# Moving the softmax normalisation to GpSimd, and re-timing loads and small vector work around attention in a two-layer conditioned transformer kernel

### What is the reference?

```python
# layer 0: transformer block, 16 heads of 64, with modulation by the condition c
sh_msa, sc_msa, g_msa, sh_mlp, sc_mlp, g_mlp = split(silu(c) @ W_mod + b_mod, 6)
x = x + g_msa * (attention(layernorm(x) * (1 + sc_msa) + sh_msa, W_qkv) @ W_out + b_out)
x = x + g_mlp * (gelu((layernorm(x) * (1 + sc_mlp) + sh_mlp) @ W1 + b1) @ W2 + b2)
# layer 1: linear attention, 16 heads of 16
xn = layer_norm(x, norm_g, norm_b)
q = softmax(xn @ Wq + bq, over the head's 16); k = softmax(xn @ Wk + bk, over the tokens)
ctx = k^T v per head;  y = q @ ctx
h = silu(layer_norm(y, sn_g, sn_b) * (1 + scale) + shift) @ out_W + out_b
return x + gate * h
```

### Which lines change?

- GpSimd takes the normalisation (`OT = o_raw * rec`) of pairs 0 to 6, except pair 6's second half; it also takes the small operations that end the modulation.
- In pair 7, VectorE adds 9 of the 14 exponential blocks (before: 7), two of them of the first half.
- The bias on `xs` is added in four pieces at d = 2 to 5 of pair 0 rather than in one at d = 4.
- In pair 1 the load of the output weights is issued ahead of the loads of the next q, k and v weights.
- Three of the four value products of the next sample's first pairs move from beside the first MLP product into the linear attention.
- In the linear attention, the first half of the product with `cm` and its copies come ahead of the second transpose; the last bias and one softmax division come later on VectorE.

```diff
-BIAS_STEP = 4
-WO_STEP = 8
-STAT_STEPS = (1, 3)
+BIAS_STEPS = (2, 3, 4, 5)
+STAT_STEPS = (1, 4)
 LEAD_STEP = 6
-VECTOR_ADDS = 9
+VECTOR_ADDS = (6, 7) + tuple(range(TT + 1, STEPS))
...
-BESIDE_W1 = {2 * n + 1: item for n, item in enumerate(LEADING)}
+BESIDE_W1 = {2 * n + 1: ("proj", k) for n, k in enumerate((0, 1, 3, 2))}
+BESIDE_W1[9] = ("v", 0)
 BESIDE_W2 = NEXT_UNITS[:8]
 AFTER_W2 = NEXT_UNITS[8:]
+LATE_VALUES = [("v", 1), ("v", 2), ("v", 3)]
...
+POOL_PAIR = 2 * (TT - 1)
+POOL_ADDS = PAIRS * POOL_PAIR - len(VECTOR_ADDS)
+def additions(b, p, s):
+    if p == PAIRS - 1 and s in VECTOR_ADDS:
+        return True, b * len(VECTOR_ADDS) + VECTOR_ADDS.index(s) + 1
+    return False, b * POOL_ADDS + p * POOL_PAIR + s - s // TT
...
+                    if p == 1:
+                        sp.wait_ge(mod_done, MOD_OPS)
+                        sp.wait_ge(st_full, (b * PAIRS + p) * STEPS + 1 + ST_CREDIT)
+                        sp.dma_start(Wof[:, :, :], W_out.rearrange(rows, p=P)).then_inc(wo_ld, 16)
...
+            def modulation_rest():
+                pool.wait_ge(mod_step, 6)
...
+            def normalise(b, p, c):
+                g2 = (b * PAIRS + p) * 2 + c
+                pool.wait_ge(rec_done, g2 + 1)
+                pool.wait_ge(o_free, g2 + 1 + 1)
+                g_.tensor_tensor(OT[:, p, c * CH:(c + 1) * CH], o_raw[:, :], rec[:, :], ALU.mult).then_inc(norm_done, 1)
...
+                        if s == 0 and p > 0:
+                            normalise(b, p - 1, 0)
+                        if s == 0 and 1 < p < PAIRS - 1:
                             attention_rest(b, p - 2)
-                        if s == 10 and last:
-                            attention_rest(b, p - 1)
-                        if s == WO_STEP and 0 < p < 7:
+                        if last and s in (6, 10):
+                            attention_rest(b, PAIRS - 3 if s == 6 else PAIRS - 2)
+                        if s == TT and 0 < p < PAIRS - 1:
+                            normalise(b, p - 1, 1)
                             output_weights(b, p - 1)
+                        if s == TT and b == 0 and p == 0:
+                            modulation_rest()
...
-                        if last and s >= VECTOR_ADDS:
+                        if last and s in VECTOR_ADDS:
...
+                def add_bias_part(n):
+                    if n == 0:
+                        v.tensor_tensor(gbias[:, :, :], gates[:, b, 0:1, :], rowbias[:, 0:1, :], ALU.mult).then_inc(gbias_done, 1)
+                        for h in range(2):
+                            dve.wait_ge(x_ld[h], (b + 1) * 16)
+                        dve.wait_ge(gbias_done, 3 * b + 1)
+                    i = v.tensor_tensor(xs[:, 2 * n:2 * n + 2, :], xs[:, 2 * n:2 * n + 2, :],
+                                        gbias[:, :, :].to_broadcast([P, 2, D]), ALU.add)
+                    if n == 3:
+                        i.then_inc(bias_done, 1)
...
                     for d in range(STEP2):
                         max_unit(2 * d)
-                        if d == 0 and p > 0:
-                            normalise(b, p - 1, 0)
                         max_unit(2 * d + 1)
-                        if d == 3 and p > 0:
-                            if last:
+                        if last:
+                            if d == 3:
                                 over_sums(b, p - 1, 1)
                                 normalise(b, p - 1, 1)
-                            else:
-                                over_sums(b, p - 1, 1, 0)
-                        if d == 4 and p > 0 and not last:
-                            over_sums(b, p - 1, 1, 1)
-                            normalise(b, p - 1, 1)
-                        if d == 6 and not last:
-                            over_sums(b, p, 0, 0)
-                        if d == 6 and last:
-                            over_sums(b, p, 0)
-                            normalise(b, p, 0)
-                        if d == 7 and not last:
-                            over_sums(b, p, 0, 1)
+                                add_last(p, 6)
+                                add_last(p, 7)
+                            if d in STAT_STEPS:
+                                statistics_of_next(STAT_STEPS.index(d))
+                            if d == 4:
+                                add_last(p, 9)
+                            if d == 5:
+                                over_sums(b, p, 0)
+                                add_last(p, 10)
+                                add_last(p, 11)
+                                normalise(b, p, 0)
+                            if d == 6:
+                                add_last(p, 12)
+                                add_last(p, 13)
+                            if d == 7:
+                                attention_rest(b, 0)
+                                add_last(p, 14)
+                                add_last(p, 15)
+                            continue
+                        if d in (3, 4) and p > 0:
+                            over_sums(b, p - 1, 1, d - 3)
+                        if d in (6, 7):
+                            over_sums(b, p, 0, d - 6)
                         wanted = product_beside(p, d)
                         if wanted:
                             projection(b, wanted[0], 1 - par, wanted[1], RING[b, p, wanted[1]][0])
-                        if b == 0 and p == 0 and d == 3:
-                            modulation_rest()
-                        if p == 0 and d == BIAS_STEP:
-                            v.tensor_tensor(gbias[:, :, :], gates[:, b, 0:1, :], rowbias[:, 0:1, :], ALU.mult).then_inc(gbias_done, 1)
-                            for h in range(2):
-                                dve.wait_ge(x_ld[h], (b + 1) * 16)
-                            dve.wait_ge(gbias_done, 3 * b + 1)
-                            v.tensor_tensor(xs[:, :, :], xs[:, :, :], gbias[:, :, :].to_broadcast([P, TT, D]),
-                                            ALU.add).then_inc(bias_done, 1)
-                        if last:
-                            if d in STAT_STEPS:
-                                statistics_of_next(STAT_STEPS.index(d))
-                            for s in (2 * d, 2 * d + 1):
-                                if s >= VECTOR_ADDS:
-                                    add_last(p, s)
-                            if d == 7:
-                                attention_rest(b, 0)
+                        if p == 0 and d in BIAS_STEPS:
+                            add_bias_part(BIAS_STEPS.index(d))
...
-                over_sum(1, 4)
                 dve.wait_ge(krs_done, b + 1)
                 for h in range(KD):
                     dve.wait_ge(ctx_full, b * 2 + h + 1)
                     v.scalar_tensor_tensor(cm[:, h, :], ps[:, h, 0:P], krs[:, h:h + 1], blockdiag[:, :],
                                            ALU.mult, ALU.mult).then_inc(ctx_done, 1)
-                add_bias(b, 2, slice(0, TT))
+                over_sum(1, 4)
                 for h in range(2):
                     for t in range(4 * h, 4 * h + 4):
                         dve.wait_ge(ya_done, b * 8 + t + 1 + 2)
                         tile_statistics(Y, t)
                     statistics(b, 3, h)
+                    if h == 0:
+                        add_bias(b, 2, slice(0, TT))
                     scale_rows(b, 3, h, Y)
...
-                        if last:
-                            if d == 7:
-                                attention_lead(b, PAIRS - 1, slice(0, CH))
+                        if last and d == 6:
+                            act.wait_ge(fill_done, (b + 1) * PAIRS * STEPS)
+                            attention_lead(b, PAIRS - 1, slice(0, CH))
...
-                for t in range(TT):
-                    act.wait_ge(ya_full, b * 8 + t + 1)
-                    a.copy(Y[:, t, :], ps[:, 2 + t % 2, 0:D]).then_inc(ya_done, 1)
-                layer_norm(b, 3, ACT.Silu)
+                    beside(LATE_VALUES[c])
+                    for t in range(4 * c, 4 * c + 4):
+                        act.wait_ge(ya_full, b * 8 + t + 1)
+                        a.copy(Y[:, t, :], ps[:, 2 + t % 2, 0:D]).then_inc(ya_done, 1)
+                layer_norm(b, 3, ACT.Silu, [0])
+                beside(LATE_VALUES[2])
+                layer_norm(b, 3, ACT.Silu, [1])
...
-                pe.wait_ge(q_done, b * 2 + 1)
-                queries_transposed(0)
-                pe.wait_ge(q_done, b * 2 + 2)
-                pe.wait_ge(qt_done, b * 4 + 2)
-                queries_transposed(1)
-                pe.wait_ge(ctx_done, b * 2 + 2)
-                for t in range(TT):
-                    if t % 4 == 0:
-                        pe.wait_ge(qt_done, b * 4 + 2 * (t // 4) + 2)
-                    pe.wait_ge(ya_done, b * 8 + t + 1)
-                    for h in range(KD):
-                        i = mm(ps[:, 2 + t % 2, h * P:(h + 1) * P], QT[:, h, t * P:(t + 1) * P], cm[:, h, :], start=True, stop=True)
```

(97 more changed lines are left out.)

### What does the profiler show before the change?

How to read it: one execution, slowest core, us unless ns; L and a number is a source line. 1 busy time by engine, 2 the same in 40 slices (tenths; PEclk the granted TensorE clock), 3 DMA queues, 4 the chain that set the end, 5 groups by cost and what they waited for, 6 DMA issues and landing times. The chain is left out here.

```text
span 1154.8 us, 17676 instructions
## 1 busy us (share of the span) xinstructions
PE 1090.4 (94%) x6816; PEld 712.9 (62%) x6816; DVE 764.1 (66%) x1148; ACT 731.8 (63%) x862; POOL 638.0 (55%) x331
## 2 busy tenths in 40 slices
PE   6999989999999999899988998999999999989996
PEld 5655555555565553788776565655556565449985
DVE  4656656666766677765784656576766666767685
ACT  3176767767777679283245766776777777765443
POOL 2066588868777877000103675987777787811000
PEclk9999999999999999999999999999999999999999
DMA  5000010000000010201002001000000000020100
GB/s 160 19 1 10 12 45 10 1 10 10 10 2 11 10 47 2 81 1 46 1 1 83 10 1 47 10 11 1 19 1 10 11 1 1 1 74 10 38 1 37
DMA packets 27362, 24.61 MB, mean 21 GB/s; under 512 B 6416, under 2 KB 24720, under 8 KB 27280
## 3 DMA queue, kind: packets, MB, share of 16 engines
q1 hardware_dynamic: 27280, 23.49, 6.7%
HBM read 21.38 MB, written 2.10 MB: 20 GB/s over the span
## 5 line engine op out<-in xcount | busy, mean ns | idle before, releaser
L566 POOL TENSOR_TENSOR acc<-acc,pb 128x1024 f32<-128x1024 f32 x180 | 439.8, 2443 | 97.3 <-ACT pb L1122 81.2
L721 DVE TENSOR_REDUCE mpart<-ps 128x1 f32<-128x512 f32 x512 | 328.7, 684 | 202.7 <-PE ps L1295 200.5
L1122 ACT ACTIVATE pb<-ps 128x1024 f32<-128x1024 f32 x256 | 258.7, 1022 | 154.9 <-PE ps L1325 141.3
L1295 PE MATMUL ps<-pt 64*128 64x512 f32 x1536 | 236.6, 413 | 19.5 <-DVE mpart L721 19.5
L1346 PE MATMUL ps<-pb,vn 128*64 128x512 f32 x1024 | 247.5, 605 | 1.2 <-ACT o_raw L1098 1.2
L1084 ACT COPY ps<-mb 128x1024 f32<-128x1024 f32 x222 | 225.8, 1017 | 17.9 <-ACT pb L1122 0.4
L1295 PEld LDWEIGHTS ps<-pt 64*128 64x128 f32 x1536 | 134.7, 186 | 143.7 <-issue 96.7
L1325 PE MATMUL ps<-pt 64*128 64x512 f32 x1536 | 203.0, 394 | 9.5 <-ACT ps L1084 9.2
L1325 PEld LDWEIGHTS ps<-pt 64*128 64x128 f32 x1536 | 143.2, 185 | 54.5 <-ACT ps L1084 20.1
L1346 PEld LDWEIGHTS ps<-pb,vn 128*64 128x64 f32 x1024 | 62.5, 136 | 114.7 <-issue 87.0
L480 POOL TENSOR_SCALAR veps<-mv 128x4 f32<-128x4 f32 x16 | 3.2, 197 | 228.3 <-DVE mv L651 228.1
(11 more groups left out here) (159 smaller groups left out, 1623.2 us busy)
## 6 DMA issues: line engine op xcount, KB each, us to landing
wraw<-in_L_cond_W_qkv_dram SPq DMA_DIRECT2D x32, 128.0 KB, 2.2
xs<-in_x_dram SPq DMA_DIRECT2D x4, 512.0 KB, 4.5
wvraw<-in_L_cond_W_qkv_dram SPq DMA_DIRECT2D x16, 128.0 KB, 2.2
Wof<-in_L_cond_W_out_dram SPq DMA_DIRECT2D x2, 1024.0 KB, 5.4
W1s<-in_L_cond_W_dram SPq DMA_DIRECT2D x2, 1024.0 KB, 4.9
W2s<-in_L_cond_W_dram SPq DMA_DIRECT2D x2, 1024.0 KB, 7.2
out_dram<-xs SPq DMA_DIRECT2D x4, 512.0 KB, 2.6
Wm<-in_L_cond_W_mod_dram SPq DMA_DIRECT2D x2, 512.0 KB, 5.7
```

The costliest lines, as they stand in the source:

```text
L566: g_.tensor_tensor(acc[:, c, :, :], other, pb[:, s % 4, :, :], ALU.add).then_inc(presum_done, 1)
L721: v.tensor_reduce(mpart[:, h * TPC + t, kc:kc + 1], ring[bank], AX.X, ALU.max).then_inc(ring_free[bank], 1)
L1122: a.activation(pb[:, s % 4, :, :], st[s % 2], ACT.Exp, scale=DH ** -0.5).then_inc(exp_done, 1)
L1295: i = mm(ring[banks[h]], q[par][hs, qs], k[par][hs, ks], start=(q is qh and k is kh), stop=q is ql)
```

### How fast was the old version?

| | before |
|---|---|
| median of 3 runs | 1160.73 us |
| profiled execution: its time, its span | 1156.77 us, 1154.8 us |
| TensorE matmul busy | 1090.4 us (94%) |
| VectorE busy | 764.1 us (66%) |
| ScalarE busy | 731.8 us (63%) |
| GpSimd busy | 638.0 us (55%) |
| mean granted TensorE clock | 0.991 |

### What was predicted before the run?

The prediction took TensorE to bound the kernel, busy 98.6 of 100 us in the middle pairs. Gains of 7, 3, 3, 3 and 4 us summed to 20 us, less 5 us for GpSimd: 1145 us, range 1134 to 1156.

### Did it help?

Change in run time: -3.2%.

The changed kernel takes 1123.25 us (median of 4 runs, 1121.23 to 1124.36), against 1159.87 us (1158.81 to 1160.87) for the kernel before on the same chip: 36.6 us less, a ratio of 0.9682 with a 95% interval of 0.9665 to 0.9700.

What follows compares the result with a forecast made beforehand.

Steps and rivals of the forecast that it cites:

- the one on GpSimd: In the pairs: 5 us taken back, as GpSimd, busy 79 of 100 us, also normalises and some gaps only move.
- The load order: Pair 1: issuing the output weights' load first ends GpSimd's 13.4 us wait; about 3.5 us a sample, 7 in all.
- The end of pair 7: End of pair 7, TensorE idle 3.2 us of ten: more additions on VectorE relieve GpSimd; 1.5 us a sample, 3 in all.
- The bias in pieces and the modulation on GpSimd: Pair 0: both remove bursts on VectorE that delay maxima; 3 us.
- The linear attention: Linear attention: reordering gives about 3 us at the second sample's end; in the first, value products fill gaps, about 4 us.

### Why was the prediction wrong?

The direction was right; the size was not: 15 us were forecast and 36.6 us measured. The step that failed is the one on GpSimd, in sign as well as in size. It took 5 us back because GpSimd, busy 79 of 100 us in the pairs, was also to do the normalisation. In fact moving that multiply to GpSimd gained about 12 us, and that is the main cause of the measured outcome being outside the range: done alone on the kernel before it brought the time from 1160.3 to 1148.0 us, and undone alone in the changed kernel it cost 12.8 us (1123.25 to 1136.08 us). The load order is worth nearly as much (10.1 us alone), but 7 us of that were forecast. From a loss of 5 us to the gain of 12.0 us that the traces show in the second halves of pairs 2 to 6 it is 17 us, of the 21.6 us by which the gain exceeded the forecast.

**What the multiply cost, and why.** In the second half of each of pairs 2 to 6 VectorE's multiply of the raw output met a GpSimd addition that was already running. It took 1.8 us instead of 0.69 us, the row maxima behind it came late, TensorE waited 0.69 us for them, and the half took 0.97 us longer. GpSimd doing the multiply in 1.29 us, in its own order between two additions, ends the meeting. That it was the meeting and not VectorE's load was tested: with the multiply on VectorE as before, and GpSimd's addition made to wait for it, the kernel took 1122.2 us, as fast as the change, and the multiply took 0.69 us. The kernel before had held a sign of the same: in pair 1 of the second sample GpSimd stood still for the weights, and there VectorE's multiply took 0.69 us and no wait of TensorE followed; in pair 2 it met an addition. Timeline of the kernel before, pair 1 and then pair 2:

```profile
703.61 0.69 DVE L695 TENSOR_TENSOR OT<-o_raw,rec 128x512 f32<-128x512 f32 x1
706.15 0.84 PE L1295 MATMUL ps<-pt 64*128 64x512 f32 x6
```

```profile
759.25 2.37 POOL L566 TENSOR_TENSOR acc<-pb 128x1024 f32<-128x1024 f32 x1 [0.98 <-ACT pb L1122]
760.35 1.81 DVE L695 TENSOR_TENSOR OT<-o_raw,rec 128x512 f32<-128x512 f32 x1
763.75 0.97 PE L1295 MATMUL ps<-pt 64*128 64x512 f32 x6 [0.69 <-DVE mpart L721]
```

Not every meeting costs time. In the first halves the multiply met a GpSimd subtraction (`OTl`) and mostly took 1.84 us or more too, in the kernel before and in the one whose addition waits, and those halves took 25.74 to 25.78 us in both, against 25.74 to 25.76 us in the changed kernel. In the second half of pair 6 of the second sample another VectorE operation, the one that spreads the negated maxima over `mlb`, took 2.88 us instead of 0.69 us beside a GpSimd addition; that stretch was 27.50 us and became 24.20 us.

The Trainium skill, "SBUF — State Buffer", section "Who interferes with whom", says that a VectorE instruction with two inputs in SBUF contends with a GpSimd instruction that reads SBUF, that the second to start is blocked until the first ends, and that a reduction on this chip does not contend. The traces agree: the multiply of two SBUF tensors went from 0.69 to 1.8 us, while the 512 maxima reductions were 0.63 to 0.69 us each in the changed kernel, GpSimd running or not.

The prediction had read the busy shares of GpSimd (79%) and TensorE (98.6%) as the room that was left. The 1.4% that TensorE stood idle in the middle pairs looked like no room for a gain; at 0.97 us in each second half it comes to 9.7 us over those of pairs 2 to 6, and the one slow spread of the maxima adds 2.3 us.

**The load order.** The forecast of 7 us was about right: the load alone moved the two second halves of pair 1 from 30.8 and 31.0 us to 26.7 us, 8.3 us, and the kernel from 1160.3 to 1150.2 us. Those stretches gain 10.3 us in the change, as they then also profit from the multiply on GpSimd. The mechanism held: undoing the order alone in the changed kernel brought back an 8.4 us wait of GpSimd for the weights and a 7.8 us wait of an exponential for GpSimd, and cost 14.4 us. That is more than the load gained alone: in the first sample the second half of pair 1 was then 2.0 us longer than in the kernel before, and there the load took 7.5 us to land, against 5.4 us.

**The end of pair 7.** Forecast 3 us, measured 5.2 us to the first GELU. TensorE's waits of 3.19 and 1.77 us ahead of the output product are gone. No run separated the parts of this gain.

**The bias in pieces and the modulation on GpSimd.** Forecast 3 us, measured -1.3 us, a term that did not come. In the first half of pair 0 the pieces cost 2.4 us and in the second half they give 2.1 us back, in both samples alike, though only the first has the modulation. The cost is again a meeting: the product that makes `gbias` and the first piece fell beside GpSimd additions and took 1.41 and 2.66 us, where that product took 0.42 us in the kernel before and a free piece takes 0.69 us, and TensorE then waited 2.18 us for the maxima behind them. No run moved that piece alone. Timeline of the changed kernel:

```profile
71.97 8.02 POOL L620 TENSOR_TENSOR acc<-acc,pb 128x1024 f32<-128x1024 f32 x3 [0.99 <-ACT pb L1167]
75.11 2.66 DVE L889 TENSOR_TENSOR xs<-xs,gbias 128x512 f32<-128x512 f32 x1
78.52 0.96 PE L1344 MATMUL ps<-pt 64*128 64x512 f32 x6 [2.18 <-DVE mpart L755]
```

The rest of the loss is no larger than what unchanged code varies by: the first copy of the maxima came between 53.7 and 55.9 us in all the traces.

**The linear attention.** Forecast 4 us in the first sample, where products of the next one fill gaps, and 3 us in the second. From the first GELU to the next sample the first gained 7.7 us, a term that was sized too small; that these products cause it was read from their places in the trace, and not tested alone. Part of it is the clock: over this stretch the mean granted clock was 0.97 in the kernel before (499 to 618 us) and 1.00 in the changed one (487 to 598 us). The second sample lost 0.8 us. There the earlier half product was about 2 us ahead of the kernel before, and the same blocking as in the pairs took it back: the moved bias addition held GpSimd's step of 0.19 us for 2.14 us, TensorE stood 2.40 us, and 12 products then took 4.89 us at a lowered clock (4.46 us in the kernel before, also at a lowered one). With that addition alone moved behind the second scaling, the stretch was 3.9 us shorter than in the change and about 3 us shorter than in the kernel before, as forecast, and the kernel took 1119.7 us; the whole kernel's time alone does not tell this from the change (ratios 0.9665 and 0.9682 to the kernel before, with intervals that overlap).

### What carries over to other kernels?

When VectorE and GpSimd work side by side, look for one operation with two durations: a short one while the other engine rests and one about as long as the other's remaining time while it runs. Such a pair can be taken apart in time or given to one engine, and a busy share shows nothing of it. Whether it costs anything is read from what waits behind the long one: in this kernel TensorE waited for it in the second halves and not in the first. An idle share of a per cent or two on the bounding engine is worth a look at one period of the loop before it is written off, as it recurs in every period.

### What did the runs show of the hardware?

The blocking goes both ways, and a tiny instruction can wait for a big one: GpSimd's step on 128x4 elements took 0.19 us alone and 2.14 us beside VectorE's 2.26 us addition. The changed kernel's summaries by tile (minimum, median and maximum in ns) show which VectorE operations can be held: that from `mx` to `mlb` in SBUF can, up to 2.65 us; the reduction from PSUM and the subtraction with one operand in PSUM never were, in 512 and 64 executions.

```profile
L765 DVE TENSOR_SCALAR mlb<-mx x32: 693/695/2647, 50.4 to 970.2; 128x1024 f32<-128x1024 f32 x32
L755 DVE TENSOR_REDUCE mpart<-ps x512: 626/681/694, 38.2 to 969.2; 128x1 f32<-128x512 f32 x171
L742 DVE TENSOR_TENSOR pt<-ps,pt x64: 680/691/693, 22.3 to 941.6; 128x512 fp32r<-128x512 f32 x64
```

A lost clock can cost as much as the wait ahead of it. In the tail TensorE stood 2.40 us, and the granted clock over the next windows was 0.87, 0.50 (1.2 GHz, the lower level) and 0.78; with the wait shortened to 0.46 us it stayed at 1.00, although TensorE then stood 1.67 us a little later. In the kernel before TensorE stood 1.99 us at this place, and the clock fell too (0.62 from 1140 to 1144 us). The 12 products at the lower clock took 2.0 us longer, beside the 1.9 us that the blocking added to TensorE's wait.
